# Flamingo cross-attention block on eight cores: x1 centred before the second product, W sums taken off GpSimd

## The chip, the cores and the metric

The kernel runs on one Trainium2 chip, on all 8 of its cores. The metric is the device time in microseconds of the slowest core. There are no collectives: each core owns 256 of the 2048 token rows and reads everything else that it needs from HBM.

## What is computed

Two sublayers with residuals, over x of 2 x 1024 tokens by 2048 features. The reference, cut:

```
x = x + tanh(g_xattn) * matmul(fake_quant(layernorm(x)), fake_quant(ctx))
h = layernorm(x)
base = einsum('bsd,od->bso', h, base_W)
probs = softmax(h @ router_W.T)                  # 8 experts, the best 2 kept, renormalised
mid  = einsum('bsd,edr->bser', h, lora_A) * weight_of_expert
x = x + tanh(g_ffn) * (base + 2 * einsum('bser,erd->bsd', mid, lora_B))
```

`fake_quant` rounds to 256 levels about a zero point. The context of a batch is 2048 x 2048, W is 2048 x 2048.

## The kernel before

It is written engine by engine, with semaphores by hand; the order on each engine is the order of the code. A core's 256 tokens are M = 2 tiles of 128. Call x1 the result of the first sublayer.

**First stage, the context.** The context comes in NC = 16 pieces of 512 x 512 numbers (1 MB each), four column blocks c of CP = 4 pieces p. For each piece q ACT rounds it to 16 bits (`ctx_to_u16`, L448), DVE makes bf16 of it (`ctx_widen`, L574), and PE multiplies both token tiles with it (`unit_piece`, L855, eight products of 512 columns). The zero points need the column sums of the context: DVE adds the halves of each piece, folds them and adds the pieces (L605, L587, L596), and one product with ones (`col_sums`, L869) sums over the partitions. When a column is complete, DVE adds sums and products to x (`x1_block`, L619 and L625) and PE turns the 512 columns of x1 (`transpose_x1`, L885) through PSUM into x1T, of which ACT keeps the upper half (`h_hi`, L483) and DVE the lower half (`h_lo`, L683).

**Second stage, W.** W comes in NP = 32 pieces i (512 KB each): 4 column blocks n of 8 pieces p, each 2 blocks of 128 rows. A product in full precision is made of three in fp32r: upper half times upper half, upper times lower, lower times upper (`three`, L873 to L875). So for each piece ACT copies the upper half (`w_hi`, L455), DVE subtracts it from the piece (`w_lo`, L654), and PE runs 12 products of 512 columns (`w_piece`). `w_lo` waits for PE to have used the buffer of the piece five before it. The same way runs the router with lora_A (L944, L946: 32 pairs) and the low rank product with lora_B (`lora`).

**The mean of x1.** x1T is not centred. The layer norm's mean enters as a correction: mean times the column sum of W. These sums are made on POOL (`sum_w`, L400 and L403, `fold`), for blocks 2 and 3 every second piece on DVE (`sum_w`, L665 to L669), turned into upper and lower halves (`w_sum_hi`, L463, `w_sum_lo`, L675), summed over the partitions by PE (`w_sums`, L931, L932), and added to x by DVE (`add_mean_term`, L731, two for each n). The router has its own sum of `ar` (L795).

**Interleaving.** Two functions give the order: `feed_order` for ACT and DVE, `product_order` for PE. While the context still runs, W pieces 0 to 5 are converted and multiplied as far as their part of x1T is there. The SP queue issues all transfers in order; `W_AFTER` says behind which context piece a W piece is loaded, and a W load waits for `w_lo` and for the sum over the piece that lay in its buffer:

```
W_AFTER = {4: 0, 5: 1, 8: 2, 10: 3, 12: 4, 14: 5, 15: 6}

def load_w(i):
    if i >= RAW:
        sp.wait_ge(wl_ready, i - RAW + 1)
        sp.wait_ge(*summed(i - RAW))
```

The stores of output blocks 0 and 1 (`store`, L347) stand in the SP queue between W loads. The last block ends with `add_out` (L738) and its store.

Of the kernel before, what the change touches and what calls it, by code (L numbers as in the profile page):

```python
# [4 lines left out]
F32 = mybir.dt.float32  # L5
# [9 lines left out]
P = 128  # L15
# [10 lines left out]
CS = 4  # L26
# [3 lines left out]
RAW = 6  # L30
HI = 5
LO = 5
PAIRS = 2
TH = 3
QS = 2 * CP
# [8 lines left out]
WARM = 32  # L44
KIB = 1024


def feed_order():


    steps = []
    for q in range(NC):
        c, p = q // CP, q % CP
        steps.append(("context", q))
        if c >= 1 and p == 0:
            steps.append(("x1", c - 1))
        if c >= 1 and p == 1:
            steps.append(("convert", 2 * (c - 1)))
        if c >= 1 and p == (1 if c == 1 else 2):
            steps.append(("split", c - 1))  # L60
        steps.append(("sums", q))
        if c >= 1 and p == 2:
            steps.append(("convert", 2 * c - 1))
    return steps + [("x1", NB - 1), ("convert", 6), ("split", NB - 1), ("convert", 7), ("convert", 8)]


def product_order():


    steps = []  # L70
    for q in range(NC):
        c, p = q // CP, q % CP
        steps.append(("context", q))
        if c >= 1 and p == 0:
            steps.append(("transpose", c - 1))
        if c >= 1 and p == (1 if c == 1 else 2):
            steps.append(("base", 2 * (c - 1)))
        if p == CP - 1:
            steps.append(("term", c))
            if c >= 1:  # L80
                steps.append(("base", 2 * c - 1))
    return steps + [("transpose", NB - 1), ("base", 6), ("base", 7), ("base", 8)]
# [4 lines left out]
PIECES = [(n, p) for n in range(NB) for p in range(WP)]  # L87
PIECES.insert(WP - 2, PIECES.pop(WP))
STAGE1 = WP + 1

DVE_SUMS = [i for i, (n, p) in enumerate(PIECES) if n >= 2 and p % 2]

W_AFTER = {4: 0, 5: 1, 8: 2, 10: 3, 12: 4, 14: 5, 15: 6}


AR_AT, ARSUM_AT, LB_AT, ROUTER_AT, MID_AT = (STAGE1 + i for i in (1, 3, 4, 5, 6))
MID_SPLIT_AT, LORA_AT, MEAN0_AT, OUT_AT = 2 * WP + 2, 2 * WP + 2, 2 * WP + 1, 2 * WP + 4
STATS_AT, NORM_AT = {STAGE1: (0, 1), STAGE1 + 2: (2, 3)}, STAGE1 + 3
WSUM_AT = {STAGE1 + 1: 0, 2 * WP: 1, 3 * WP: 2, NP - 1: 3}
SUM0_AT, SUM1_AT, MEAN_AT = STAGE1 + 2, 2 * WP + 2, 2 * WP  # L100

# [4 lines left out]

# [11 lines left out]
def build(nc, x, ctx, wt, ar, lb, scal, out):  # L120
    es = ExitStack()
    with es:
# [9 lines left out]

# [894 lines left out]
```

## Time and profile before

| what | us |
|---|---|
| device time, median of 3 runs | 209.47 |
| lowest and highest of them | 207.39, 210.26 |
| span of the profiled execution (slowest core, core 7) | 207.2 |
| spans of the eight cores in it | 199.5 to 207.2 |
| DVE busy, PE busy, ACT busy, POOL busy | 179.3, 164.7, 92.3, 80.4 |

The profile is of one execution. The span is from the first to the last instruction of a core; the page gives no device time of that execution beside it, and the runs shown lie 0.2 to 3.1 above the span. PE is TensorE, DVE is VectorE, ACT is ScalarE, POOL is GpSimd, SP is SyncE. "Start to start" is the distance of two instructions on one engine: the durations of neighbours overlap a little. The granted clock is the share of TensorE's full clock, 2.4 GHz, that it was given.

### The profile page before, as it was taken

Reading aid. Unit: us, or ns where it says so; the run is one execution under the profiler, and the core shown is the slowest. Engines: PE = TensorE matmul, PEld = TensorE weight load, DVE = VectorE, ACT = ScalarE, POOL = GpSimd, SP = SyncE. Lnnn points to the kernel's source line nnn. Section 1 sums busy time; section 2 is a strip of 40 time slices with the busy share of each in tenths; the row PEclk is TensorE's granted clock in tenths of the full one; section 3 lists DMA queues with packets and bytes.
Section 4 is the critical chain, followed back from the end, with each engine's and each line's share of the span. In section 5 each row is a group of like instructions: output and inputs, shape, how many; then the busy total and the mean of one; then the engine's idle time right before and its main releaser. Section 6 shows DMA issues by size and latency. Waiting matters only on the chain.

```text
span 207.2 us, 2143 instructions; the slowest of 8 cores (199.5 to 207.2 us)
## 1 busy us (share of the span) xinstructions
PE 164.7 (79%) x744; PEld 122.6 (59%) x744; DVE 179.3 (87%) x238; ACT 92.3 (45%) x86; POOL 80.4 (39%) x43
## 2 busy tenths in 40 slices
PE   0037967499994991596995999947999999999993
PEld 0036423165662660274883998826888888888881
DVE  3488879999999999879999989999999969999231
ACT  6047685994895791019600083049621242331100
POOL 3000002405444399377899102940440099700200
PEclk9999999769999999588888589996988888888887
DMA  4999999999999958943650331502729991320002
GB/s 115 259 255 348 337 339 349 359 324 343 346 334 316 354 188 242 294 186 104 198 175 32 101 106 32 170 0 104 217 96 293 168 288 55 101 94 11 0 0 101
DMA packets 9659, 40.06 MB, mean 193 GB/s; under 512 B 1200, under 2 KB 1200, under 8 KB 7344
## 3 DMA queue, kind: packets, MB, share of 16 engines
q1 hardware_dynamic: 9648, 39.92, 60.6%
q8 instruction: 6, 0.10, 0.2%
q14 instruction: 5, 0.04, 0.0%
HBM read 37.82 MB, written 2.10 MB: 193 GB/s over the span
## 4 chain that ended last, share of the span: by engine, by line
DVE 38%; PE 32%; DMA 13%; issue 11%; SPq 2%; ACT 2%; DVEq 0%
DMA ctx_stage<-in_ctx 13%; DVE w_lo L654 10%; PE acc L873 6%; PE acc L875 5%; PE acc L874 5%; DVE ctx_quant L574 5%; DVE ctx_pair_sums L605 3%; DVE ar_hi_lo L799 2%; PE aT_psum L875 2%; PE aT_psum L873 2%; PE aT_psum L874 2%; PE extra_psum L875 2%; PE extra_psum L873 2%; PE extra_psum L874 2%; DVE bn_chunks_x L631 2%
## 5 line engine op out<-in xcount | busy, mean ns | idle before, releaser
L403 POOL TENSOR_TENSOR w_sums<-w_sums,w_stage 128x1024 f32<-128x1024 f32 x20 | 58.5, 2924 | 44.4 <-DMA w_stage<-in_wt 42.7
L654 DVE TENSOR_TENSOR w_lo<-w_stage,w_hi 128x1024 fp32r<-128x1024 f32 x32 | 54.1, 1706 | 0.3 <-ACT w_hi L455 0.2
L873 PE MATMUL acc<-w_hi,x1T_hi 128*128 128x512 f32 x96 | 43.4, 452 | 6.2 <-DVE w_lo L654 6.2
L855 PE MATMUL acc<-ctx_quant,aT 128*128 128x512 bf16 x128 | 33.4, 411 | 13.0 <-DVE ctx_quant L574 13.0
L455 ACT ACTIVATE w_hi<-w_stage 128x1024 fp32r<-128x1024 f32 x32 | 33.0, 1052 | 23.6 <-PE aT_psum L875 14.9
L875 PE MATMUL acc<-w_hi,x1T_lo 128*128 128x512 f32 x96 | 41.1, 428 | 0.0
L874 PE MATMUL acc<-w_lo,x1T_hi 128*128 128x512 f32 x96 | 40.9, 426 | 0.0
L448 ACT ACTIVATE ctx_u<-ctx_stage,scalars,constants 128x2048 uint16<-128x2048 f32 x16 | 33.5, 2093 | 12.5 <-DMA ctx_stage<-in_ctx 12.3
L855 PEld LDWEIGHTS acc<-ctx_quant,aT 128*128 128x128 bf16 x128 | 12.2, 103 | 30.0 <-DVE ctx_quant L574 15.5
L873 PEld LDWEIGHTS acc<-w_hi,x1T_hi 128*128 128x128 f32 x96 | 20.8, 216 | 11.7 <-DVE w_lo L654 6.8
L400 POOL TENSOR_SCALAR w_sums<-w_stage 128x1024 f32<-128x1024 f32 x4 | 7.4, 1859 | 42.0 <-DMA w_stage<-in_wt 28.9
L874 PEld LDWEIGHTS acc<-w_lo,x1T_hi 128*128 128x128 f32 x96 | 20.7, 216 | 4.4
L875 PEld LDWEIGHTS acc<-w_hi,x1T_lo 128*128 128x128 f32 x96 | 20.3, 211 | 4.6
L574 DVE TENSOR_SCALAR ctx_quant<-ctx_u 128x2048 bf16<-128x2048 uint16 x16 | 14.4, 899 | 2.7 <-ACT ctx_u L448 2.7
L838 PE MATMUL aT_psum<-identity_bf,a_rows 128*128 128x128 bf16 x32 | 3.1, 264 | 15.0 <-DVE a_rows L560 15.0
L416 POOL TENSOR_TENSOR w_sums<-w_sums,w_sums_by_dve 128x512 f32<-128x512 f32 x2 | 3.0, 1522 | 25.6 <-DVE w_sums_by_dve L669 25.6
L605 DVE TENSOR_TENSOR ctx_pair_sums<-ctx_quant 128x1024 f16<-128x1024 bf16 x16 | 11.7, 733 | 0.0
L838 PEld LDWEIGHTS aT_psum<-identity_bf,a_rows 128*128 128x128 bf16 x32 | 2.4, 118 | 15.4 <-issue 13.5
L483 ACT ACTIVATE x1T_hi<-aT_psum 128x512 fp32r<-128x512 f32 x6 | 3.3, 589 | 15.6 <-PE aT_psum L885 15.6
L596 DVE TENSOR_TENSOR ctx_col_sums<-ctx_col_sums,ctx_pair_sums 128x512 f16<-128x512 f16 x12 | 9.2, 768 | 0.1
L731 DVE SCALAR_TENSOR_TENSOR x_rows<-sums_psum,w_sum_factor,x_rows 128x512 f32<-128x512 f32 x8 | 5.6, 746 | 4.2 <-PE sums_psum L932 4.2
L587 DVE TENSOR_TENSOR ctx_pair_sums<-ctx_pair_sums 128x512 f16<-128x512 f16 x12 | 9.1, 758 | 0.0
(155 smaller groups left out, 262.0 us busy)
## 6 DMA issues: line engine op xcount, KB each, us to landing
ctx_stage<-in_ctx SPq DMA_DIRECT2D x16, 1024.0 KB, 13.3
w_stage<-in_wt SPq DMA_DIRECT2D x32, 512.0 KB, 4.9
x_rows<-in_x SPq DMA_DIRECT2D x8, 256.0 KB, 6.8
out<-x_rows SPq DMA_DIRECT2D x8, 256.0 KB, 3.4
ar_stage<-in_ar SPq DMA_DIRECT2D x1, 1088.0 KB, 7.8
lb_stage<-in_lb SPq DMA_DIRECT2D x1, 1024.0 KB, 11.3
scalars<-in_scal SPq DMA_DIRECT2D x1, 3.0 KB, 1.6
```

The source lines that it names most:

```text
L403: pool.tensor_tensor(to, to, piece, ALU.add).then_inc(done, 1)
L448: act.activation(ctxu[:, q % QS, :, :], cst[q % CS][:, :, :], ACT.Identity, scale=inv2, bias=z2).then_inc(cu_ready, 1)
L455: act.activation(wh[i % HI][:, :], wst[i % RAW][:, :], ACT.Copy).then_inc(wh_ready, 1)
L574: dve.tensor_scalar(ctxq[:, q % QS, :, :], ctxu[:, q % QS, :, :], TOP, -MID, ALU.min, ALU.add)\
L587: dve.tensor_tensor(to, pr[:, 0, :], pr[:, 1, :], ALU.add).then_inc(pairs_folded, 1)
L596: dve.tensor_tensor(to, to, pair[q % PAIRS][:, 0, :], ALU.add).then_inc(csum_ready, 1)
L605: dve.tensor_tensor(pair[q % PAIRS][:, :, :], ctxq[:, q % QS, 0:PK // 2, :], ctxq[:, q % QS, PK // 2:PK, :], ALU.add).then_inc(pair_ready, 1)
L654: dve.tensor_tensor(wl[i % LO][:, :], wst[i % RAW][:, :], wh[i % HI][:, :].bitcast(F32), ALU.subtract).then_inc(wl_ready, 1)
L855: ins = pe.matmul(unit_bank(c, m)[:, :], aT[:, k, tok(m)], ctxq[:, q % QS, kk, :], start=(k == 0), stop=(k == K - 1))
L873: pe.matmul(out_, lh, rh, start=first, stop=False)
L874: pe.matmul(out_, lh, rl, start=False, stop=False)
L875: return pe.matmul(out_, ll, rh, start=False, stop=final)
```

## The change

x1T is centred, and the corrections by sums of W go, except for the pieces that are multiplied before the mean is known.

- Six raw pieces: W pieces 0 to 5 (block n = 0, rows p = 0 to 5) are multiplied with x1T as it stands, of which only the first 12 of 16 row blocks are kept (`raw_piece`, x1T of 3 columns). Their correction is one product of the mean with the sum of these six pieces (`raw_sum` on DVE, `mean_term` on PE).
- All others use x1cT, the centred one. Its last column block is centred before it is turned (`centre`, `transpose_centred`, `c_hi`, `c_lo`). The first three are centred where they stand turned: PE spreads the negated mean over the partitions (`mean_rows`, by `mean_diagonal`), and for each block DVE adds it to the upper half, adds the lower half (`shift`), ACT takes the new upper half (`shift_hi`), DVE the new lower half (`shift_lo`).
- POOL only sets constants. DVE's sums of W, the corrections on x and the sum of `ar` go.
- The context's sums: instead of folding each piece, DVE adds whole pieces of 2048 halfwords (`ctx_sum`, 11 of them); PE multiplies the four parts with ones (4 products, and 4 more on the last piece itself, `col_sums_end`).
- Tables (`CONVERT_AT`, `RAW_AT`, `TRANSPOSE_AT`, `SPLIT_AT`, `STATS_AT`, ...) replace the two order functions: a number in them is the piece behind which a step stands. Context stage buffers: 5 for 4. Ring of rounded pieces: 6 for 8. W: six own buffers for the raw pieces, then a ring of 6 in the place of the rounded pieces; six buffers of halves for 5.
- x is loaded in 4 transfers instead of 8. Three W pieces stand among the context loads instead of 7. All stores stand behind all W loads. PE's 32 warm-up products go.
- The last W piece: its products for token tile 1 run behind the low rank, in two halves of 256 columns, each with its own addition and store.

The core of the diff:

```diff
-CS = 4
+CS = 5
+QS = 6
-RAW = 6
-HI = 5
-LO = 5
+NRAW = 6
+RING = 6
+HL = 6
...
-W_AFTER = {4: 0, 5: 1, 8: 2, 10: 3, 12: 4, 14: 5, 15: 6}
+W_AFTER = {6: (0,), 11: (1,), 12: (2,), 15: (3, 4, 5)}
...
+SHIFT_AT, SHIFT_HI_AT, SHIFT_LO_AT = {9: 0, 11: 1, 13: 2}, {10: 0, 13: 1, 15: 2}, {11: 0, 13: 1, 14: 2}
...
             def load_w(i):
-                if i >= RAW:
-                    sp.wait_ge(wl_ready, i - RAW + 1)
-                    sp.wait_ge(*summed(i - RAW))
+                if i >= NRAW + RING:
+                    sp.wait_ge(wl_ready, i - RING + 1)
+                elif i >= NRAW:
+
+                    q = NC - RING + i - NRAW
+                    sp.wait_ge(pe_unit, M * (q + 1))
...
-            for i in range(NP):
-                if i not in DVE_SUMS:
-                    sum_w(i)
-                if PIECES[i][1] == WP - 1:
-                    fold(PIECES[i][0])
...
+            def ctx_sum(q):
+                c, p = q // CP, q % CP
+                to = csum[c % 2][:, :, :]
+                dve.wait_ge(c_conv, q + 1)
+                if p == 1:
...
+                    dve.tensor_tensor(to, ctxq[:, (q - 1) % QS, :, :], ctxq[:, q % QS, :, :], ALU.add)\
+                        .then_inc(csum_ready, 1)
+                else:
+                    dve.wait_ge(csum_ready, (CP - 1) * c + p - 1)
+                    dve.tensor_tensor(to, to, ctxq[:, q % QS, :, :], ALU.add).then_inc(csum_ready, 1)
...
+            def shift(c):
+                part = slice(PK * c, PK * (c + 1))
+                dve.wait_ge(meanp_ready, 1)
+                dve.wait_ge(rl_ready, M * (c + 1))
+                dve.tensor_tensor(cf[:, part, :], rh[:, part, :].bitcast(F32),
+                                  meanp.unsqueeze(1).to_broadcast([P, PK, TOK]), ALU.add).then_inc(shifted, 1)
+                dve.wait_ge(shifted, 2 * c + 1)
+                dve.tensor_tensor(cf[:, part, :], cf[:, part, :], rl[:, part, :].bitcast(F32), ALU.add).then_inc(shifted, 1)
+
+            def shift_lo(c):
+                part = slice(PK * c, PK * (c + 1))
+                dve.wait_ge(ch_ready, M + c + 1)
+                dve.tensor_tensor(cl[:, part, :], cf[:, part, :], ch[:, part, :].bitcast(F32), ALU.subtract).then_inc(cl_ready, 1)
...
+            for i in range(len(RAW_AT), NRAW):
+                raw_piece(i)
+                if i == TURN_PE:
+                    transpose_centred()
+            for i in range(NRAW, NP - 1):
+                w_piece(i)
...
+            lora(NB - 1, 1).then_inc(acc_done, 1)
+            lora(NB - 1, 0, False)
+            pe.wait_ge(wl_ready, NP)
+            w_products(NP - 1, 0, True).then_inc(acc_done, 1)
+            pe.wait_ge(c_added, M * (NB - 1))
+            for h in range(2):
+                for kk in range(WK):
...
+                ins.then_inc(half_done, 1)
```

Where this moves instructions, three places of the built programs. The first is DVE from the widening of the last context piece on, in the kernel before (`ctx_quant` is the widened piece, `ctx_pair_sums` and `ctx_col_sums` the folded sums, `sums_psum` their sum over the partitions, `acc` the products):

```order
L574 TENSOR_SCALAR ctx_quant<-ctx_u_55 128x2048
L587 TENSOR_TENSOR ctx_pair_sums_61<-ctx_pair_sums_61 128x512
L605 TENSOR_TENSOR ctx_pair_sums_62<-ctx_quant 128x1024
L596 TENSOR_TENSOR ctx_col_sums_66<-ctx_col_sums_66,ctx_pair_sums_61 128x512
L587 TENSOR_TENSOR ctx_pair_sums_62<-ctx_pair_sums_62 128x512
L596 TENSOR_TENSOR ctx_col_sums_66<-ctx_col_sums_66,ctx_pair_sums_62 128x512
L619 SCALAR_TENSOR_TENSOR x_rows<-sums_psum,constants,x_rows 128x512 x2
L625 SCALAR_TENSOR_TENSOR x_rows<-acc,constants,x_rows 128x512 x2
L654 TENSOR_TENSOR w_lo_78<-w_stage_71,w_hi_83 128x1024
```

And the same place now:

```order
L543 TENSOR_SCALAR ctx_quant<-ctx_u_60 128x2048
L633 TENSOR_TENSOR w_lo_99<-w_raw_87,w_hi_93 128x1024
L633 TENSOR_TENSOR w_lo_100<-w_raw_88,w_hi_94 128x1024
L575 SCALAR_TENSOR_TENSOR x_rows<-sums_psum,constants,x_rows 128x512 x2
L581 SCALAR_TENSOR_TENSOR x_rows<-acc,constants,x_rows 128x512
L587 BN_STATS bn_chunks_x_115<-x_rows 128x6
```

Between the last widening and the additions to x there are no sums any more, and two conversions of W.

The second place is DVE at the centred blocks, which is new (`x1cT_whole` is the centred block, `x1T_hi` and `x1T_lo` the halves of the turned x1, `sums_psum` the spread mean, `w_ring` the W pieces):

```order
L633 TENSOR_TENSOR w_lo_99<-w_ring_63,w_hi_93 128x1024
L604 TENSOR_TENSOR x1cT_whole<-x1T_hi,sums_psum 128x1024
L607 TENSOR_TENSOR x1cT_whole<-x1cT_whole,x1T_lo 128x1024
L633 TENSOR_TENSOR w_lo_100<-w_ring_64,w_hi_94 128x1024
L633 TENSOR_TENSOR w_lo_101<-w_ring_65,w_hi_95 128x1024
L612 TENSOR_TENSOR x1cT_lo<-x1cT_whole,x1cT_hi 128x1024
```

The first centred block stands behind the conversion of W piece 9 and its lower half behind that of piece 11; the other two follow in the same way.

The third place is the SP queue about the last context pieces, before:

```order
L335 DMA ctx_stage_59<-in_ctx 128x2048
L342 DMA w_stage_76<-in_wt 128x1024
L335 DMA ctx_stage_60<-in_ctx 128x2048
L342 DMA w_stage_71<-in_wt 128x1024
L342 DMA w_stage_72<-in_wt 128x1024
L342 DMA w_stage_73<-in_wt 128x1024
L363 DMA ar_stage<-in_ar 128x2176
L365 DMA lb_stage<-in_lb 128x2048
```

And now:

```order
L323 DMA ctx_stage_70<-in_ctx 128x2048
L338 DMA w_raw_86<-in_wt 128x1024
L323 DMA ctx_stage_71<-in_ctx 128x2048
L323 DMA ctx_stage_72<-in_ctx 128x2048
L323 DMA ctx_stage_68<-in_ctx 128x2048
L338 DMA w_raw_87<-in_wt 128x1024
L338 DMA w_raw_88<-in_wt 128x1024
L338 DMA w_raw_89<-in_wt 128x1024
L338 DMA w_ring_66<-in_wt 128x1024
L355 DMA ar_stage<-in_ar 128x2176
```

Six W pieces stood ahead of the last context piece, three stand there now; `lb` has moved behind W piece 11.

## Rows read from the trace of the kernel before

**Rows 1.** The page: one line with the busy time of every engine.

```profile
PE 164.7 (79%) x744; PEld 122.6 (59%) x744; DVE 179.3 (87%) x238; ACT 92.3 (45%) x86; POOL 80.4 (39%) x43
```

**Rows 2.** Windows of core 7: stretch, length, busy time (count), clock, DMA share, GB/s.

```profile
0.00:11.00 11.00, 0.00 (x0) 0.00 (x0) 4.25 (x15) 3.37 (x6) 1.73 (x13) 1.00 0.77 189
11.00:72.00 61.00, 48.07 (x273) 28.77 (x274) 57.36 (x96) 44.95 (x34) 14.86 (x6) 0.94 0.99 335
72.00:88.00 16.00, 9.42 (x40) 5.07 (x39) 15.23 (x16) 6.18 (x7) 12.28 (x5) 0.84 0.79 245
...
104.00:122.00 18.00, 15.70 (x73) 14.05 (x72) 17.26 (x23) 1.96 (x3) 10.55 (x4) 0.75 0.35 111
...
152.00:204.00 52.00, 51.68 (x197) 42.52 (x196) 40.95 (x41) 11.44 (x12) 15.46 (x8) 0.81 0.38 107
```

**Rows 3.** Whom PE waited for: us in total, times, longest.

```profile
PE acc L855 <- DVE ctx_quant L574: 13.0, 6, 6.6
```

**Rows 4.** Timeline of DVE, core 7: start, us, instruction.

```profile
80.17 3.36 DVE L654 TENSOR_TENSOR w_lo<-w_stage,w_hi 128x1024 fp32r<-128x1024 f32 x1
83.45 1.75 DVE L574 TENSOR_SCALAR ctx_quant<-ctx_u 128x2048 bf16<-128x2048 uint16 x1
```

**Rows 5.** Timeline of POOL, core 7.

```profile
77.35 5.10 POOL L403 TENSOR_TENSOR w_sums<-w_sums,w_stage 128x1024 f32<-128x1024 f32 x2
```

**Rows 6.** Line L654, all instances: ns minimum, median, maximum.

```profile
L654 DVE TENSOR_TENSOR w_lo<-w_stage,w_hi x32: 1199/1220/3421, 39.1 to 189.6; 128x1024 fp32r<-128x1024 f32 x32
```

**Rows 7.** Timeline of PE, core 7, ten products, first and last.

```profile
152.05 0.43 PE L875 MATMUL extra_psum<-w_hi,x1T_lo 128*128 128x512 f32 x1
...
154.41 0.43 PE L875 MATMUL aT_psum<-w_hi,x1T_lo 128*128 128x512 f32 x1
```

**Rows 8.** Timeline of PE, core 0, six products, first and last.

```profile
177.72 0.39 PE L874 MATMUL acc<-w_lo,x1T_hi 128*128 128x512 f32 x1
...
178.85 0.39 PE L873 MATMUL acc<-w_hi,x1T_hi 128*128 128x512 f32 x1
```

**Rows 9.** Timeline of PE, core 7, five products, first and last.

```profile
97.33 0.63 PE L874 MATMUL acc<-w_lo,x1T_hi 128*128 128x512 f32 x1
...
99.04 0.63 PE L875 MATMUL acc<-w_hi,x1T_lo 128*128 128x512 f32 x1
```

**Rows 10.** Windows of core 0, same columns as rows 2.

```profile
152.00:168.00 16.00, 16.00 (x63) 13.29 (x62) 13.39 (x16) 4.65 (x5) 4.66 (x3) 0.82 0.74 235
168.00:192.00 24.00, 23.95 (x106) 19.39 (x104) 21.77 (x19) 5.95 (x6) 10.11 (x5) 1.00 0.18 62
```

**Rows 11.** Timeline of PE, core 4, seven router pairs, first products of first and last.

```profile
120.67 0.34 PE L944 MATMUL aT_psum<-ar_hi_lo,x1T_hi 128*128 128x272 f32 x1
...
122.09 0.34 PE L944 MATMUL aT_psum<-ar_hi_lo,x1T_hi 128*128 128x272 f32 x1
```

**Rows 12.** Timeline of DVE, core 7, folds of 512 and 1024.

```profile
72.16 0.42 DVE L587 TENSOR_TENSOR ctx_col_sums<-ctx_pair_sums 128x512 f16<-128x512 f16 x1
72.49 0.68 DVE L605 TENSOR_TENSOR ctx_pair_sums<-ctx_quant 128x1024 f16<-128x1024 bf16 x1
73.09 0.69 DVE L574 TENSOR_SCALAR ctx_quant<-ctx_u 128x2048 bf16<-128x2048 uint16 x1
```

**Rows 13.** End of core 7: last product, last addition, landing of the last two stores.

```profile
203.25 0.43 PE L875 MATMUL acc<-lb_hi,midT_lo 128*128 128x512 f32 x1
...
203.72 0.75 DVE L738 SCALAR_TENSOR_TENSOR x_rows<-acc,gate_rstd,x_rows 128x512 f32<-128x512 f32 x1 [1.61 <-PE acc L875]
...
DMA to landing us min/median/max: 2.3/2.3/2.4
```

**Rows 14.** Groups of instructions: count, busy us, mean ns.

```profile
L448 ACT ACTIVATE ctx_u<-ctx_stage,scalars,constants 128x2048 uint16<-128x2048 f32 x16 | 33.5, 2093 | 12.5 <-DMA ctx_stage<-in_ctx 12.3
...
L654 DVE TENSOR_TENSOR w_lo<-w_stage,w_hi 128x1024 fp32r<-128x1024 f32 x32 | 54.1, 1706 | 0.3 <-ACT w_hi L455 0.2
...
L619 DVE SCALAR_TENSOR_TENSOR x_rows<-sums_psum,constants,x_rows 128x512 f32<-128x512 f32 x8 | 5.6, 740 | 2.0 <-PE sums_psum L869 2.0
```

More of the change, by code:

```diff
@@ L43 @@
 TOP = 255.0
-WARM = 32
 KIB = 1024
[L48 to L64, printed above, removed]
@@ L171, in build @@
+        wh = [at(f"w_hi{r}", WHI + 4 * KIB * r, [P, WK * NW], F32R) for r in range(HL)]
+        wl = [at(f"w_lo{r}", WLO + 4 * KIB * r, [P, WK * NW], F32R) for r in range(HL)]
         o = [LAST]
@@ L839, in transpose_a @@
                     ins.then_inc(tp_ready, 1)
-            def warm_up():
-                for _ in range(WARM):
-                    pe.matmul(colp[:, 0:P], idb[:, :], idb[:, :], start=True, stop=True)
             def unit_piece(q, m):
@@ new lines, in col_sums_end, with three @@
+            def col_sums_end():
+                pe.wait_ge(c_conv, NC)
+                for kk in range(PK):
+                    ins = pe.matmul(colp[(NB - 1) % 2][:, :], ones16[:, :], ctxq[:, (NC - 1) % QS, kk, :],
+                                    start=False, stop=(kk == PK - 1))
+                ins.then_inc(col_done, 1)
+            def three(out_, lh_, ll_, rh_, rl_, first, final):
+                pe.matmul(out_, lh_, rh_, start=first, stop=False)
+                pe.matmul(out_, lh_, rl_, start=False, stop=False)
+                return pe.matmul(out_, ll_, rh_, start=False, stop=final)
@@ new lines, in w_products @@
+            def w_products(i, m, final=False):
+                n, pp = PIECES[i]
+                for kk in range(WK):
+                    k, part = WK * pp + kk, slice(kk * NW, (kk + 1) * NW)
+                    if i < 16 and k % PK == 0:
+                        pe.wait_ge(cl_ready, split(k // PK, m))
+                    ins = three(bank(n, m), ch[:, k, tok(m)], cl[:, k, tok(m)], wh[i % HL][:, part],
+                                wl[i % HL][:, part], kk == 0 and (n, pp) in ((1, 6), (2, 0), (3, 0)), final and kk == WK - 1)
+                return ins
@@ new lines, in w_piece @@
+            def w_piece(i):
+                n, pp = PIECES[i]
+                pe.wait_ge(wl_ready, i + 1)
+                if n == 1 and pp == 6:
+                    pe.wait_ge(x1_ready, x1_at(NB - 1, M - 1))
+                if n == 2 and pp == 0:
+                    pe.wait_ge(mbl_ready, 1)
+                if n == 3 and pp == 0:
+                    pe.wait_ge(mtl_ready, 1)
+                for m in range(M):
+                    ins = w_products(i, m)
+                ins.then_inc(w_used, 1)
@@ new lines, in mean_rows, with mean_term @@
+            def mean_rows():
+                pe.wait_ge(diag_ready, M)
+                pe.wait_ge(col_added, NB + 1)
+                for m in range(M):
+                    ins = pe.matmul(meanp[:, tok(m)], onesf[:, :], diag[:, m, :], start=True, stop=True)
+                ins.then_inc(meanp_ready, 1)
+            def mean_term():
+                pe.wait_ge(mbl_ready, 1)
+                pe.wait_ge(wsuml_ready, 1)
+                for m in range(M):
+                    three(bank(0, m), mbh[:, tok(m)], mbl[:, tok(m)], wsumh[:, :], wsuml[:, :], False, False)
```

753 lines of the change are left out of this document (357 added, 396 removed).

## The prediction

> **What bounds the kernel now.** I read the shares of busy time first, then the windows by stage, then who PE waits for, then the rows of DVE and POOL where PE waits longest. DVE is busy for 87% of the span and POOL for 39% [rows 1]. By windows the run has two parts [rows 2]. Up to 72 us the DMA engines are full (share 0.99 at 335 GB/s). From 72 on they are not, yet PE is busy for only 9.42 of the next 16 us. DVE is full there (15.23 of 16), and PE's longest kind of wait is for a context piece that DVE widens: 13.0 us in 6 waits, one of 6.6 [rows 3]. The reader is to see why DVE is late: at 80.17 one `w_lo` took 3.36 us and at 83.45 one `ctx_quant` 1.75 [rows 4], while the same shapes take 1.22 at the median [rows 6] and 0.69 at 73.09 [rows 12]. Both fall beside or right behind POOL's `w_sums` additions, two of which stand at 77.35 with 5.10 us and which wait on DVE in turn [rows 5]. From 152 on PE is the bound (51.68 of 52 us) at a granted clock of 0.81 [rows 2]. So: DMA, then DVE held up by POOL, then PE.
>
> **Context stage.** POOL's sums go, and with them DVE's own sums of W, the reduction of `ar`, the eight additions of a sum of W to x, and three of four conversions of such sums. `w_lo` falls from a mean of 1.71 (54.1 us for 32, [rows 14]) to about 1.14 start to start (1.22 less an overlap of 0.08): 18 us of DVE. The sums over the context change from folds of 512 and 1024 to 11 additions of 2048 halfwords. These are bounded by rows: 512 take 0.33 start to start and 1024 take 0.60 [rows 12], so 2048 take 1.13; if the new form ran at the fp32 pace of `w_lo` it would take 2.3. I take 1.13, the same types in the same engine. A column of four pieces then costs DVE 4 widens of 0.60, 3 sums of 1.13, two double x1 additions of 1.4 (two of 0.74 less an overlap, [rows 14]), one `w_lo` 1.14, and four operations of 512 fp32 (lower half of x1, statistics), which I price at 0.65, half a `w_lo` and its start: 12.3 us. Its loads are 4.2 MB of context and about 0.5 MB of W, at 335 GB/s 14.0 us. DVE is under DMA, by 1.7 us in a column; at 2.3 a sum it would be over, by 1.8, some 6 us in all, which I keep for the range. PE gets 16 more sum products, and so 48 products of 0.23 in a column, 11.0 us, and eight transposes: under the 14 too, while the clock is up. The 32 warm-up products go; what they hid is PE's slow start, which the six piece buffers and the DMA bound cover; uncovered, it is one piece of PE, 2 us.
>
> When does the last context piece land? Ahead of it stand x (2.10 MB), 16 pieces of 1.049 and, with the new table, 3 pieces of W of 0.524 instead of 6: 20.45 MB. By 11 us 2.1 MB had moved, the rest at 335 GB/s needs 54.8: T = 65.8. x in rows of 4 KB instead of 2 could gain up to 2 us, a stall of the five stages cost as much: 64 to 68. Then ACT's 2.09 [rows 14], the widen 0.60, and 12 products (four of the sum, eight of the piece) at 0.23: PE is free at T + 5.4 = 71.2. The raw pieces 3, 4 and 5 stand there as cover: 36 products, at least 8.1 us. Behind them DVE has two `w_lo` (2.3), four additions (3.0), statistics and mean (about 2.4) and the centring of one tile; that is ready near T + 11.5, against PE's two raw pieces done at T + 10.8. Of the 6.6 us for which PE stood between 72 and 88 about one is left.
>
> **Centred stage.** New on DVE: for each of three blocks two additions and one subtraction of 1024 fp32 (1.14 each by [rows 6], 10.3 us), five sums of raw pieces (5.7), and about 4 us of small ones. Before piece 10 PE runs four pieces (10.9 us at full clock); in them DVE does five `w_lo` and three block operations, 9.1 us, behind the transposed mean rows, which need piece 6 done. It comes out within about 1 us for each block. A miss is a stall of 1 to 3 us, three times; I put 3 us in the sum, 0 to 9 in the range. Behind `w_lo` on ACT wait the higher halves of the next pieces, and for those the ring of loads; `ar` (1.1 MB) and `lb` (1.0 MB) stand in SP's queue ahead of W 7 and W 12; `lb` waits for the turned centred tile, near T + 13, which is before W 11 has landed. The loads of W 7 to 11 wait for the context's last products, so they land from T + 11 on at 1.6 us each, before PE's need at T + 18. The stores now stand behind all loads: SP no longer waits for DVE's output between two loads, and nothing waits for the stores but the end.
>
> **PE's work** after T + 5.4: 36 raw products, 25 pieces of 12, 24 for the low rank, 6 for the mean, 6 for half of the last piece: 372 of 512 columns. A product takes 0.226 start to start at granted 1.00 (core 0, [rows 8]) and 0.262 at 0.81 (core 7, [rows 7]). Both occur in one execution: core 0 ran at 0.82 from 152 to 168 and at 1.00 after, with PE busy all the time [rows 10]; core 7, which ended last, stayed at 0.81. I take the middle for the slowest core, 0.245: 91.1 us (84.1 and 97.5 as ends). The router's 32 pairs take 0.237 at full clock [rows 11], 7.6 to 9: 8.2. Ten transposes and two mean rows of 128 columns, at half a router pair each with something for their waits: 2. The last piece by halves is 12 products of 256 columns, which can't be shorter than half of 0.245 and are at most whole: 1.5 to 2.9; I take 2.6, because a weight load is not halved. Sum 103.9 (95.2 to 111.4).
>
> **Tail.** In the kernel before, the last addition took 0.75 and its store 2.3 [rows 13], with issue and end 3.7 after the last product. Half an addition and half a store give back 0.4 to 0.8: 3.2. That pays about what the halved products cost.
>
> **Sum**: 71.2 + 103.9 + 3 + 3.2 = 181.3 against the span of 207.2 of the profiled execution, 25.9 less. Its own device time is not shown; the runs shown lie 0.2 to 3.1 above that span, their median 209.47 by 2.3. So 183.6, rounded 184.
>
> **The rivals.** (A) PE's granted clock stays low through the whole W stage. For it: PE will be dense on all eight cores from 71 on, and cores fell to 0.81 just in the dense stretch; core 7 did not come back in 52 us. Against it: core 0 came back with PE still busy. Price: 372 times 0.017 over my middle, 6.4, the router 0.8: 191. The Trainium skill, "TensorE: Matmul & The Clock Gate", Part 1 on the HAM clock gate, says that a die on which three cores or more run dense products is taken to 13/16 of the 2.4 GHz and held there while the load lasts. By that rule this rival is the forecast. The trace agrees in the level (0.81 and 0.82) and differs in the hold: core 0 was back at 1.00 after 168 with PE still full [rows 10].
>
> (B) The supply of the centred stage is late: the chain from mean rows to the lower half of a block, or the W ring, stops PE for 3 to 5 us at each of the three blocks and the router. For it: the margins above are near 1 us. Against it: DVE has, over the whole stage, some 78 us of work in 107: 29 `w_lo` of 1.14, the 20 us above, and about 25 for x1's last block, the router, `lb` and the output additions. 12 to 15 us more than my 3: 197.
>
> (C) The change does not take the load from DVE, because the long `w_lo` and `ctx_quant` come of something other than POOL, such as the DMA writes. Then the 18 us stay and DVE bounds both stages; with some 4 us of the centring that PE no longer hides, 184 + 18 + 4 = 206. Against it: the DMA share was 0.99 in the stretch to 72, where 14.86 us of POOL went with `w_lo` mostly at 1.22.
>
> (D) Slower: PE's clock falls to the 1.2 GHz level in the centred stage. A product then takes 0.427 (core 7, [rows 9]; the granted clock there followed waits for DVE), 0.18 over my middle. In the window from 104 to 122 the mean granted clock was 0.75 [rows 2]. If PE idles a few us before each block, the clock falls each time and half the stage may run so. It decides from 213.7 on, 30 us above the sum: about 165 of the 372 products at the lower level. With 180 of them: 216. Against it: from 152 on, with PE dense, no window shows it [rows 2, 10].
>
> **How the numbers follow.** Forecast 184 with 0.52 (its own range 176 to 189); A 191 with 0.22; B 197 with 0.16; C 206 with 0.05; D 216 with 0.05. About 2% is what a measurement of this kernel can tell from no change: 205.3 to 213.7 is "same". Forecast, A and B are faster, 0.90; C lies at the edge, 0.05 same; D slower, 0.05. The range from 175 (full clock, no stall, T at 64) to 197 leaves C and D out, and about 0.05 below and in B's tail.
>
> **What would show it.** Right: `w_lo` within 1.2 to 1.3 for nearly all 32; last widen near 68.4; the first raw piece behind it near 71 with no long wait; PE over 97% busy from there to the end; a product 0.226 or 0.262 apart. Wrong: `ctx_sums` of 2048 near 2.3; PE waits for `x1cT_lo` or `w_lo` of over 3 us; products 0.427 apart after 80; a last context piece landing after 70.

## The result

The changed kernel took 181.69 us (median of 4 runs, 180.68 to 183.32), the kernel before beside it 208.75 (4 runs, 207.39 to 210.26). The ratio is 0.8736 with a 95% interval of 0.8636 to 0.8836: faster by 26 us. I had forecast 184 within 175 to 197. The profiled execution took 180.92 us; its slowest core, core 6, has a span of 179.2, the others 176.3 to 178.5. Medians are of all runs, but the ratios, and the differences drawn from them, leave out runs in which the cores of one die ran at a lower clock and for longer than the rest (in experiment 12, where that is every run, only those cores).

The page of the changed kernel, the line that answers to [rows 1]:

```profile
PE 152.6 (85%) x734; PEld 114.1 (64%) x734; DVE 131.7 (73%) x190; ACT 90.0 (50%) x79; POOL 1.7 (1%) x13
```

DVE is busy 47.6 us less, and POOL does no more than set its constants (1.7 us). The windows of core 6, with the columns of [rows 2]:

```profile
0.00:11.00 11.00, 0.00 (x0) 0.00 (x0) 3.95 (x14) 2.97 (x4) 1.73 (x13) 1.00 0.78 187
11.00:72.00 61.00, 48.31 (x265) 26.63 (x266) 53.21 (x76) 44.62 (x32) 0.00 (x0) 1.00 1.00 337
72.00:88.00 16.00, 16.00 (x72) 12.98 (x71) 14.48 (x23) 7.99 (x11) 0.00 (x0) 0.87 1.00 322
...
104.00:122.00 18.00, 18.00 (x104) 16.32 (x103) 15.45 (x26) 8.08 (x8) 0.00 (x0) 0.87 0.47 147
...
73.40:176.10 102.70, 102.70 (x464) 86.77 (x462) 72.49 (x100) 41.24 (x42) 0.00 (x0) 0.90 0.49 162
```

From 72 to 88 us PE is busy for 16.00 of 16, where it had 9.42 before [rows 2]; from 73.4 to the last product it is never idle. Whom PE waited for in the whole run (us in total, times, longest; compare [rows 3]), and `w_lo`, all instances (ns minimum, median, maximum; compare [rows 6]):

```profile
PE aT_psum L820 <- DVE a_rows L531: 18.0, 2, 14.1
PE acc L832 <- DVE ctx_quant L543: 4.1, 3, 1.8
PE acc L871 <- DVE x_rows L567: 1.4, 2, 1.0
```

```profile
L633 DVE TENSOR_TENSOR w_lo<-w_ring,w_hi x26: 1215/1218/1226, 80.2 to 159.1; 128x1024 fp32r<-128x1024 f32 x26
L633 DVE TENSOR_TENSOR w_lo<-w_raw,w_hi x6: 1215/1218/1226, 43.3 to 78.6; 128x1024 fp32r<-128x1024 f32 x6
```

The wait of 18.0 is the start, before any context has come; behind the last context product there is no wait at all. No `w_lo` is longer than 1.23 us, where one had taken 3.42.

The chain that I had worked out, on core 6's timeline (start, us, engine): the last context piece on ACT, its widening on DVE, its products and the first raw piece behind them on PE, two products at a granted clock of 0.81 and two at full clock, the last half product, the last addition and the last stores:

```profile
68.04 2.09 ACT L413 ACTIVATE ctx_u<-ctx_stage,scalars,constants 128x2048 uint16<-128x2048 f32 x1 [1.47 <-DMA ctx_stage<-in_ctx]
...
70.17 0.69 DVE L543 TENSOR_SCALAR ctx_quant<-ctx_u 128x2048 bf16<-128x2048 uint16 x1 [0.37 <-ACT ctx_u L413]
...
71.80 1.89 PE L832 MATMUL acc<-ctx_quant,aT 128*128 128x512 bf16 x8
73.34 0.58 PE L862 MATMUL aT_psum<-w_hi,x1T_hi 128*128 128x512 f32 x1
...
110.00 0.43 PE L862 MATMUL acc<-w_hi,x1cT_hi 128*128 128x512 f32 x1
110.26 0.43 PE L863 MATMUL acc<-w_lo,x1cT_hi 128*128 128x512 f32 x1
...
165.16 0.39 PE L862 MATMUL acc<-w_hi,x1cT_hi 128*128 128x512 f32 x1
165.39 0.39 PE L863 MATMUL acc<-w_lo,x1cT_hi 128*128 128x512 f32 x1
...
175.79 1.06 DVE L807 SCALAR_TENSOR_TENSOR x_rows<-sums_psum,gate_rstd,x_rows 128x256 f32<-128x256 f32 x2
...
176.04 0.28 PE L864 MATMUL sums_psum<-w_hi,x1cT_lo 128*128 128x256 f32 x1
176.30 0.91 SPq L367 DMA_DIRECT2D out<-x_rows  x2
```

The last context piece has landed at 68.0, PE starts on the raw pieces at 73.3, its last product starts at 176.0, the span ends at 179.2.

### The profile page after: what moved, and what is told of

The parts are those of the page before. It is cut to its first block, busy times and chain, and to the rows that moved or that the text cites. A ratio compares the mean times of both kernels' runs of the same rounds, so it can differ in the third digit from the quotient of the medians.

```text
span 179.2 us, 1978 instructions; the slowest of 8 cores (176.3 to 179.2 us)
## 1 busy us (share of the span) xinstructions
PE 152.6 (85%) x734; PEld 114.1 (64%) x734; DVE 131.7 (73%) x190; ACT 90.0 (50%) x79; POOL 1.7 (1%) x13
## 4 chain that ended last, share of the span: by engine, by line
PE 63%; DMA 27%; ACT 4%; SPq 2%; DVE 2%; issue 0%; DVEq 0%
DMA ctx_stage<-in_ctx 27%; PE acc L862 9%; PE acc L863 9%; PE acc L864 9%; PE sums_psum L864 5%; PE sums_psum L863 5%; PE sums_psum L862 5%; PE aT_psum L862 4%; PE aT_psum L864 4%; PE aT_psum L863 4%; ACT ctx_u L413 4%; PE acc L939 3%; PE acc L832 3%; PE acc L941 1%; SPq L323 1%; SPq L348 1%
## 5 line engine op out<-in xcount | busy, mean ns | idle before, releaser
L413 ACT ACTIVATE ctx_u<-ctx_stage,scalars,constants 128x2048 uint16<-128x2048 f32 x16 | 33.4, 2093 | 13.5 <-DMA ctx_stage<-in_ctx 13.4
L421 ACT ACTIVATE w_hi<-w_ring 128x1024 fp32r<-128x1024 f32 x26 | 26.8, 1051 | 17.5 <-PE acc L864 11.6
L633 DVE TENSOR_TENSOR w_lo<-w_ring,w_hi 128x1024 fp32r<-128x1024 f32 x26 | 31.1, 1219 | 2.9 <-ACT w_hi L421 2.9
L862 PE MATMUL acc<-w_hi,x1cT_hi 128*128 128x512 f32 x62 | 25.7, 414 | 0.0
L863 PE MATMUL acc<-w_lo,x1cT_hi 128*128 128x512 f32 x62 | 25.6, 413 | 0.0
L864 PE MATMUL acc<-w_hi,x1cT_lo 128*128 128x512 f32 x62 | 25.6, 413 | 0.0
L864 PEld LDWEIGHTS acc<-w_hi,x1cT_lo 128*128 128x128 f32 x62 | 12.7, 204 | 2.6
L862 PEld LDWEIGHTS acc<-w_hi,x1cT_hi 128*128 128x128 f32 x62 | 12.7, 205 | 2.6
L862 PE MATMUL sums_psum<-w_hi,x1cT_hi 128*128 128x512 f32 (+1 forms) x36 | 14.2, 396 | 0.0
L864 PE MATMUL sums_psum<-w_hi,x1cT_lo 128*128 128x512 f32 (+1 forms) x36 | 14.2, 394 | 0.0
L863 PE MATMUL sums_psum<-w_lo,x1cT_hi 128*128 128x512 f32 (+1 forms) x36 | 14.2, 394 | 0.0
```

Of the source, the lines that this page charges most:

```text
L413: act.activation(ctxu[:, q % QS, :, :], cst[q % CS][:, :, :], ACT.Identity, scale=inv2, bias=z2).then_inc(cu_ready, 1)
L421: act.activation(wh[i % HL][:, :], src[:, :], ACT.Copy).then_inc(wh_ready, 1)
L633: dve.tensor_tensor(wl[i % HL][:, :], src[:, :], wh[i % HL][:, :].bitcast(F32), ALU.subtract).then_inc(wl_ready, 1)
L862: pe.matmul(out_, lh_, rh_, start=first, stop=False)
L863: pe.matmul(out_, lh_, rl_, start=False, stop=False)
L864: return pe.matmul(out_, ll_, rh_, start=False, stop=final)
```

## The experiments

They ran in three sets, each beside the kernel before. The first and the third set were on the same chip, the second on another; on which chip the result above was taken is not recorded. Times are medians in us, followed by the ratio to the kernel before of the same set. Line numbers are those of the kernel that a row comes from.

### Is it POOL?

**1. POOL busy again in the changed kernel.**

```diff
+            for i in range(NP):
+                _, landed, count = staged(i)
+                pool.wait_ge(landed, count)
+                pool.wait_ge(s_load, i + 1)
+                pool.tensor_tensor(load_[:, :], load_[:, :], load_[:, :], ALU.add).then_inc(s_load, 1)
```

> The changed kernel with POOL busy again: 32 additions of 128x1024 fp32 on a buffer of its own that nobody else reads or writes, one behind each landed piece of W; nothing is left out, no engine waits for POOL. Theory (POOL's additions stretch DVE's operations that run beside them): w_lo goes from a mean of 1.22 back to 1.6 to 1.8, block operations and ctx_quant beside an addition take 2 to 3.5; DVE, which is full from 88 to 112, falls behind there, PE waits 5 to 12 us for x1cT_lo or w_lo; 187 to 195 us. Rival (the long w_lo came of the writes of the DMA or of something else): w_lo stays at 1.22 and the time at 182 within 1%.

Measured: 203.98, ratio 0.9773 (0.9676 to 0.9871). The same kernel without the additions takes 175.8 on that chip (run 9), so they cost 28 us: more than twice what I had expected, and all but some 5 of the way back to the kernel before. DVE's operations in this run, ns minimum, median, maximum; L641 is `w_lo`, L620 the lower half of a centred block, L612 and L615 the two additions of `shift`, L589 an addition to x, L391 POOL's own:

```profile
L641 DVE TENSOR_TENSOR w_lo<-w_ring,w_hi x26: 1204/1214/2912, 91.8 to 183.2; 128x1024 fp32r<-128x1024 f32 x26
...
L620 DVE TENSOR_TENSOR x1cT_lo<-x1cT_whole,x1cT_hi x3: 1212/2846/2909, 106.1 to 122.6; 128x1024 fp32r<-128x1024 f32 x3
...
L612 DVE TENSOR_TENSOR x1cT_whole<-x1T_hi,sums_psum x3: 1206/1206/1211, 99.3 to 118.5; 128x1024 f32<-128x1024 f32 x3
...
L615 DVE TENSOR_TENSOR x1cT_whole<-x1cT_whole,x1T_lo x3: 1666/1669/1670, 100.5 to 119.8; 128x1024 f32<-128x1024 f32 x3
...
L589 DVE SCALAR_TENSOR_TENSOR x_rows<-acc,constants,x_rows x2: 734/737/740, 82.6 to 84.0; 128x512 f32<-128x512 f32 x2
...
L391 POOL TENSOR_TENSOR pool_load<-pool_load x32: 1891/2674/5193, 36.9 to 177.0; 128x1024 f32<-128x1024 f32 x32
```

Nobody reads or waits for what POOL writes, and yet operations of DVE take up to 2.9 in place of 1.22. The median of these 26 `w_lo` shows nothing of it, the maximum and the mean (1.63) do. Not all operations are hit: the two additions of `shift` follow each other in the same place of the program, and the one with an operand in PSUM (L612) keeps its 1.21, the one with both in SBUF (L615) takes 1.67. The additions to x at 82.6 and 84.0 (L589), with an operand in PSUM too, stand beside POOL's additions and keep their 0.74. It looks more like waiting for POOL than like a slower pace: `expert_weights`, only 128x16 numbers, started at 155.56, just behind an addition of POOL at 155.51, and took 1.88 in place of 0.18, as long as that addition (1.89).

Not all of the 28 us is PE standing still. The busy times in this run and in run 9:

```profile
PE 158.4 (78%) x734; PEld 114.0 (56%) x734; DVE 170.9 (85%) x190; ACT 88.9 (44%) x79; POOL 83.0 (41%) x46
PE 147.1 (85%) x734; PEld 108.6 (62%) x734; DVE 131.1 (75%) x190; ACT 89.7 (52%) x79; POOL 1.7 (1%) x13
```

For the same 734 products PE is busy 11.3 us longer: behind its waits for DVE the granted clock falls (0.52 from 92 to 96 us), and products then start 0.43 apart, the 1.2 GHz level, in place of 0.23. So a late `w_lo` costs PE the pause and a slow stretch behind it.

**2. The kernel before with hardly any work on POOL.**

```diff
-                to, piece = wsum[n % 2][:, :], wst[i % RAW][:, :]
+                to, piece = wsum[n % 2][:, 0:8], wst[i % RAW][:, 0:8]
```

> The kernel before, with POOL's additions cut to 8 of 1024 columns, so that semaphores and order stay; left out are the column sums of W but for those of DVE, and with them most of the mean's correction. Theory: w_lo falls from a mean of 1.71 to 1.22 for all 32, the last context piece is widened at about 76 and not at 83.5, PE's waits for DVE behind it fall under 3 us; the time falls by 10 to 18 us, to 191 to 199, so that most of the change's 27 us is this alone and the rest is the work of DVE that went (sums of W, additions, folds) and three pieces of W less ahead of the context. Rival (POOL matters little, the gain is of centring and order): 204 or more.

Measured: 184.46, ratio 0.8851 (0.8776 to 0.8926), 24 us less than the kernel before. The direction is the theory's, the size above its range. `w_lo` and PE's waits in it:

```profile
L659 DVE TENSOR_TENSOR w_lo<-w_stage,w_hi x32: 1207/1218/1230, 38.2 to 163.6; 128x1024 fp32r<-128x1024 f32 x32
```

```profile
PE acc L860 <- DVE ctx_quant L579: 7.9, 8, 1.7
PE acc L878 <- DVE w_lo L659: 4.1, 4, 2.9
```

The longest wait of PE for a context piece is 1.7, where it was 6.6 [rows 3]. Here too the clock moved with the edit: PE's busy time, on the mean of the eight cores, is 148.0 us, in the kernel before 160.4, for the same products. So about half of the 24 us is a higher granted clock. How much of that comes of the pauses that went is not shown: the kernel before ran at 0.81 from 152 on without a pause [rows 2]. The edit also shortens POOL's own chain, for whose result other engines wait (ACT's `w_sums_hi` 11.6 us in the kernel before). In run 1 nobody waits for POOL, so that run shows the stretching alone.

**3. Half of the additions, late.** As 1, with `for i in range(16, NP)`.

> The changed kernel with POOL's extra additions for W pieces 16 to 31 alone, 16 of 32; nothing is left out. With all 32 DVE was busy 39 us more (1.2 for each) and the time rose by some 28. Theory (what DVE loses costs time only where DVE has no slack: it is full up to 122 us, and has about 23 us free behind): 1 to 7 us above the unchanged kernel of this call. Rival (each addition costs the same wherever it falls): 13 to 15 us above.

Measured: 189.08, ratio 0.9066 (0.9017 to 0.9115): 13.3 above the 175.8 of run 9, 0.83 for each of 16 additions, as with all 32 (0.88). The rival was right and my theory of slack wrong. Windows of core 4:

```profile
104.00:122.00 18.00, 15.22 (x99) 13.59 (x98) 17.97 (x12) 8.65 (x9) 10.33 (x5) 1.00 0.40 111
122.00:152.00 30.00, 24.88 (x105) 20.07 (x104) 29.17 (x39) 12.51 (x13) 14.04 (x7) 0.94 0.35 110
```

DVE is full up to 152 (29.17 of 30). The slack that I had counted behind 122 is gone, I take it by work put off from before 122, and PE stands in between (15.22 of 18 and 24.88 of 30).

**4. POOL busy with writing alone.**

```diff
-                pool.tensor_tensor(load_[:, :], load_[:, :], load_[:, :], ALU.add).then_inc(s_load, 1)
+                for r in range(2):
+                    pool.wait_ge(s_load, 2 * i + r + 1)
+                    pool.memset(load_[:, :], 0.0).then_inc(s_load, 1)
```

> The changed kernel with POOL busy by filling instead of adding: 64 fills of 128x1024 fp32 with zero, two behind each landed W piece (about 0.95 us each, 61 us in all), which write SBUF and read nothing; nothing is left out. In the run with additions DVE's operations with two inputs in SBUF took long (w_lo 1.63 and 2.07 on the mean, ctx_sums 1.92, x1cT_lo 2.32), and those with an input in PSUM did not (x1cT_whole 1.21, x_rows 1.28). Theory (it is POOL's reading that DVE's second input in SBUF meets): w_lo and x1cT_lo stay at 1.22, time within 1.5% of the unchanged kernel. Rival (any busy POOL does it): w_lo 1.5 or more on the mean, 8 us or more above.

Measured: 176.19, ratio 0.8449 (0.8410 to 0.8488), against 0.8441 for the unchanged kernel: the same. POOL was busy for 64.8 us in it.

```profile
L642 DVE TENSOR_TENSOR w_lo<-w_ring,w_hi x26: 1206/1217/1226, 82.1 to 154.2; 128x1024 fp32r<-128x1024 f32 x26
...
L392 POOL MEMSET pool_load<- x64: 951/956/1492, 36.7 to 145.7; 128x1024 f32 x64
...
L552 DVE TENSOR_SCALAR ctx_quant<-ctx_u x16: 674/686/1509, 21.0 to 71.1; 128x2048 bf16<-128x2048 uint16 x16
```

No `w_lo` is stretched. So it is not a busy POOL as such that costs the 28 us, but a POOL that reads SBUF beside an operation of DVE with two inputs there. What the fills did stretch is of another kind, with one input: two of the 16 widenings (1.45 and 1.51 for 0.69; 16 bits, three numbers a ns) and a few small TENSOR_SCALAR operations (`mid_logits` 0.68 on the mean for 0.23). The `x_rows` of 1.28 that I had named as unhurt prove nothing: at 33.2, 48.8 and 65.7 none of them ran beside an addition of POOL; those of 0.74 in run 1 did. The Trainium skill, "SBUF — State Buffer", under "Who interferes with whom", says just this: DVE's second input from SBUF comes through a read port that it shares with GpSimd, so two inputs in SBUF meet GpSimd's reads and not its writes, an operand in PSUM does not, and DVE's fast modes with one input take both ports. All four parts agree with the rows of runs 1 and 4. The same stands in the trace of before: `w_lo` at 1706 on the mean, and L619, with one operand in PSUM, at 740 [rows 14] and never over 751, though the last of them run at 90.0, beside additions of POOL that begin at 89.1; the last addition, L738, which runs when POOL is done, takes as long (0.75, [rows 13]).

### When the context ends, and at which clock PE runs

**5. Six W pieces ahead of the last context piece.**

```diff
-W_AFTER = {6: (0,), 11: (1,), 12: (2,), 15: (3, 4, 5)}
+W_AFTER = {6: (0,), 11: (1,), 12: (2, 3), 13: (4,), 14: (5,)}
```

> The changed kernel with all six raw W pieces loaded ahead of the last context piece, three more than there; they are converted and multiplied where they were. Nothing is left out. Theory (the landing T of the last context piece sets all that follows, DMA at 335 GB/s): three times 0.524 MB is 4.7 us, the last widening comes 4.7 later and the end too: 186.4 us (185 to 187.5). Rival (PE, dense from 60 us on, sets the end and T has slack): under 183.5.

Measured: 180.53, ratio 0.8662 (0.8543 to 0.8781): below the result's 181.69, not 4.7 above. But the mean granted clock of its cores was 0.97 to 0.99, in the result's profile 0.93 to 0.96. Either the clock hung on this order, or on the chip or the moment. So I ran both side by side:

**6, 7. The changed kernel again, and run 5 again, on one chip.**

> The changed kernel once more, unchanged, on the chip of this call. In its first trace the granted clock fell to 0.81 on all eight cores between 77 and 88 us and stood there for some 45 of the 100 us behind; in four other kernels of the same products it stayed at 1.00 from 88 or 112 on. Theory 1 (the fall belongs to this kernel's row of products, dense on all cores from 60 us on without a wait): again 0.81 in those windows, mean clock 0.94, 180.5 to 183.5 us. Theory 2 (it belongs to the chip or the moment): it goes with the clock of the other kernels of this call, and at 1.00 the 372 products take some 7 us less: 174 to 176 us.

> Six raw W pieces ahead of the last context piece once more, beside the unchanged kernel on the same chip; nothing is left out. In its first run the last context piece came 5.7 us later than in the changed kernel, and the time was 180.5, not the 186.4 that I had expected, at a granted clock of 0.98 to 0.99 in place of 0.94. Theory 1 (the pause of PE, 2.5 us before the last context products, keeps the clock up, and gives back what the late T costs): again clock 0.98 or more, 179.5 to 181.5, while the unchanged kernel falls to 0.81. Theory 2 (the clock is the chip's): both at the same clock, and this one 4 to 6 us above the unchanged one.

Measured: 175.49, ratio 0.8400 (0.8326 to 0.8475) for the changed kernel, 180.82, ratio 0.8650 (0.8576 to 0.8724) for six pieces: 5.3 apart, theory 2 in both. The last context piece came to ACT (L413, first and last start) at 67.2 to 69.2 on the eight cores of the one, mean 68.1, and at 71.7 to 73.9 of the other, mean 72.9: 4.8 later. So the landing of the last context piece does set all that follows, us for us, and what looked like a free delay in run 5 was the clock. Windows of the unchanged kernel, in the result's profile and in this run:

```profile
78.00:112.00 34.00, 34.00 (x137) 28.48 (x136) 31.55 (x33) 21.42 (x23) 0.00 (x0) 0.81 0.75 243
118.00:128.00 10.00, 10.00 (x56) 8.69 (x56) 7.35 (x19) 2.06 (x4) 0.00 (x0) 1.00 0.28 97
130.00:140.00 10.00, 10.00 (x41) 8.30 (x40) 7.49 (x8) 5.92 (x7) 0.00 (x0) 0.82 0.70 246
140.00:176.00 36.00, 36.00 (x161) 29.82 (x161) 13.85 (x16) 6.06 (x6) 0.00 (x0) 0.98 0.19 59
```

```profile
88.00:170.00 82.00, 81.80 (x397) 68.81 (x396) 59.05 (x80) 34.18 (x33) 0.00 (x0) 1.00 0.50 150
```

The same products, PE busy all the time in both: once the granted clock falls to 0.81 of the 2.4 GHz level and comes back, twice; once it stays at 1.00. (The 81.80 of 82 is the end: the last product is done at 169.8.)

**8. Zeros for W.** `w_hi` scales by 0, `w_lo` subtracts the piece from itself.

> The changed kernel with both halves of every W piece made zero (ACT scales by 0, DVE subtracts the piece from itself): the same instructions in the same order on every engine, the same loads, but the moving numbers of 354 products are zeros; left out is the product with W. Theory 1a (PE's granted clock falls by how densely the engine is driven, whatever the numbers): the clock of each window as in the unchanged kernel of this call, time within 1%. Theory 1b (it falls by what the numbers cost): 1.00 from 80 us on, 174 to 176 us.

Measured: 176.31, ratio 0.8429 (0.8370 to 0.8488), the clock at 0.99 to 1.00. As the unchanged kernel of this set was at 1.00 too, it tells nothing of what the numbers cost.

**9. The changed kernel, as measure for the third set.**

> The changed kernel unchanged, as the measure for the other three of this call. If PE's granted clock stays at 1.00 behind 72 us, as on the second chip: 174.5 to 176.5 us; if it falls to 0.81 in part, as in the first trace: 180.5 to 183.5.

Measured: 175.82, ratio 0.8441 (0.8393 to 0.8489), clock 0.99 to 1.00, on the chip of the first set. So the clock stayed up in two of three measurements of this kernel, on two chips.

### How much slack the stage has

**10. More work on DVE at the centred blocks.**

```diff
                 dve.wait_ge(rl_ready, M * (c + 1))
+                for r in range(2):
+                    dve.tensor_tensor(cf[:, part, :], rh[:, part, :].bitcast(F32),
+                                      meanp.unsqueeze(1).to_broadcast([P, PK, TOK]), ALU.add).then_inc(s_load, 1)
+                    dve.wait_ge(s_load, 2 * c + r + 1)
```

> The changed kernel with two more additions of 128x1024 on DVE in front of each of the three centred blocks (the first addition done three times, same result), 2.3 us a block, 6.9 in all. Nothing is left out. By the trace of the changed kernel the lower halves of the blocks end 2.4, 2.9 and 4.4 us before PE asks for them, at a granted clock of 0.81. Theory (the stage hides about 2.5 us of DVE a block and no more): the first block costs nothing, the second and third 1 to 2.5 us each: 183.5 to 186.5 us. Rival B of the prediction in its sharp form (margins near 0, every added us stops PE): 188.6. Other rival (DVE has slack everywhere): 182 within 0.5%.

Measured: 181.8 and 182.3, ratio 0.8742 (0.8620 to 0.8863); against 0.8441 on that chip that is 6.3 us for 6.9 of work. By its size that is rival B's sharp form, but not every added us stops PE. I had read the margins of 2.4 to 4.4 us at a clock of 0.81, with PE slow; in run 6, at 1.00, the lower halves end 1.1, 0.7 and 1.4 us before PE asks for them (core 3). So the first block makes PE wait 1.4 us, the second 2.6, the third not at all. Behind the second wait eight products start 0.43 apart, the 1.2 GHz level, which is 1.6 us more than at 0.23, and in that time DVE has caught up. PE's wait in it, and PE at the second block (core 0):

```profile
PE acc L867 <- DVE x1cT_lo L617: 4.0, 2, 2.6
```

```profile
105.59 0.47 PE L867 MATMUL acc<-w_hi,x1cT_hi 128*128 128x512 f32 x1 [2.59 <-DVE x1cT_lo L617]
...
107.06 0.63 PE L867 MATMUL acc<-w_hi,x1cT_hi 128*128 128x512 f32 x1
107.48 0.63 PE L868 MATMUL acc<-w_lo,x1cT_hi 128*128 128x512 f32 x1
...
110.46 0.39 PE L869 MATMUL acc<-w_hi,x1cT_lo 128*128 128x512 f32 x1
```

**11. Stores between the W loads.**

```diff
+                if PIECES[i] == (3, 2):
+                    store(0)
+                    store(1)
...
-            for n in range(NB - 1):
-                store(n)
+            store(NB - 2)
```

> The changed kernel with the stores of output blocks 0 and 1 back between the loads of W pieces 26 and 27, as in the kernel before; nothing is left out. Theory (the prediction priced this edit at nothing): SP waits there for the additions, but W 27 to 31 have some 10 us until PE needs them: within 0.5% of the unchanged kernel of this call. Rival (the loads come late): PE waits 2 to 8 us for w_lo at piece 27: 184 to 190.

Measured: 177.84, ratio 0.8492 (0.8402 to 0.8582), against 0.8400 in that set: 2 us more, though the intervals overlap. The trace decides: four of eight cores now wait for `w_lo` at piece 27, for 0.7 to 2.2 us, the longest on core 7:

```profile
PE acc L864 <- DVE w_lo L635: 2.2, 1, 2.2
```

```profile
99.79 27.58 SPq L338 DMA_DIRECT2D w_ring<-in_wt  x8
145.18 2.43 SPq L343 DMA_DIRECT2D out<-x_rows  x4
147.65 2.36 SPq L338 DMA_DIRECT2D w_ring<-in_wt  x5
```

SP issues the loads of W 27 to 31 only at 147.65, behind the stores that waited for DVE's additions. This edit was not free.

**12. Four raw pieces within the context.**

```diff
-W_AFTER = {6: (0,), 11: (1,), 12: (2,), 15: (3, 4, 5)}
+W_AFTER = {6: (0,), 11: (1,), 12: (2,), 13: (3,), 15: (4, 5)}
-CONVERT_AT = {7: 0, 11: 1, 12: 2}
+CONVERT_AT = {7: 0, 11: 1, 12: 2, 14: 3}
```

> The changed kernel with raw W piece 3 loaded behind context piece 13 and converted and multiplied behind piece 14, so four raw pieces stand within the context stage in place of three; nothing is left out. Theory (T comes 1.6 us later; PE has 2.7 less to do behind it; the cover of DVE's chain to the centred tile is 2.7 shorter, its own chain 1.1, which makes PE wait 1.5): 0 to 1.5 us above the unchanged kernel. Rival (the chain of DVE has more slack than the trace shows): 1 us below, and then this is the faster version.

`RAW_AT` is changed as `CONVERT_AT`. The spans of its cores are 174.3 to 177.2 (mean 175.5), those of the unchanged kernel in run 9 171.2 to 174.4 (mean 173.0): 2.5 us more. On core 3 the last context piece came at 69.8 in place of 68.0, and PE waited 0.9 for the centred tile and 0.5 for `w_lo`. The theory's direction, somewhat above its range; the changed kernel's own table is the better one, and none of these runs points to a faster version.

## Why the prediction came out

The time fell within the range and 2.3 us below the forecast. By its own steps:

- **What bounds it, and why DVE was late.** DVE held up by POOL was the reading, and runs 1 to 4 show it from both sides: 24 us of the gain come with POOL's additions gone and nothing else changed, and 28 go when POOL adds beside the new kernel. In both the granted clock moved too, and PE's own products make up 12 and 11 us of the difference; in run 1 the slow products follow PE's waits, while for run 2 it is open how much of the clock POOL had cost. Beyond run 2 the change gained 9 us more (184.5 to 175.5 or 175.8): 5.3 are the three pieces of W that no longer stand ahead of the context (runs 6 and 7); the rest I put down to PE's waits for `w_lo` that run 2 still has (4.1), without a run of its own. The centring that gives the change its shape is what lets the sums go; by itself it gained no time that I could find.
- **Price of that load.** Rival C had it at 18 us of `w_lo` and 4 more, 206 us. In run 1 it was 28: `w_lo` is not alone, other operations with two inputs in SBUF pay when they meet an addition, and PE's pauses bring the low clock behind them, which the rival's price left out. This term was too small.
- **T, the landing of the last context piece**: 65.8, measured 68.0 on core 6, the end of its range (65.4 to 68.0 on the eight cores). By 68.0 some 21.3 MB had moved (11 us at 187 GB/s and 57 at 337), 0.8 more than the 20.45 that I had counted ahead of it, and on every other core 21.0 or more had moved by its own landing; so transfers that stand behind the last piece in the queue ran beside it. The step that failed is the count of bytes, not the rate.
- **Behind T**: 5.4, measured 5.3. The new sums cost what they were priced at: 1.23 long and 1.14 start to start, not 2.3.
- **Stalls in the centred stage**: 3 us, measured none, and none at full clock either (runs 6 and 9). The prediction's reading, that each block comes out within about 1 us, was right (0.7 to 1.4 us to spare at full clock, over 2 at 0.81); the 3 us on top were a reserve, and no stall came to use it. Run 10 shows how thin the margin is.
- **PE's work**: 103.9, measured 102.7 (73.4 to 176.1). The router took 8.0 (112.36 to 120.39) for 8.2. The halved products took 1.4 for 2.6: 12 of 256 columns, 0.12 apart, so they are half as long as whole ones and the weight loads cost nothing more. The remaining 372 come out at 0.245, the middle that I took, but for no reason that I had: in the result's profile the granted clock was 0.81 for about half of the stage (0.90 on the mean of 73.4 to 176.1), in two other measurements for none of it, and then the term is its lower end, 84, and the time 175.5.
- **Tail**: 3.2, measured 3.1.
- **Stores behind the loads**: in the sum at nothing, by run 11 worth up to 2 us.

The misses are +2.2 up to the start of PE's work at 73.4, -3.0 of stalls, -1.2 of products and -0.1 at the end, together -2.1: 179.2 for 181.3. They cancel in part, and the number is better than its terms.

Of the rivals, A (the clock stays low) came true for about half of the stage in the first trace and not at all in two later measurements. The Trainium skill's rule, "TensorE: Matmul & The Clock Gate", Part 1 on the HAM clock gate, of 13/16 held under dense load on a die, agrees with the level (0.81) and with no more: on two chips eight cores ran dense for over 80 us at 1.00. B (late supply) did not happen but is near, by runs 10 and 11. C and D did not happen.

## What to carry to other kernels

An addition that is moved to GpSimd is not free because GpSimd is idle: before counting it as free, look in the trace for the maximum and the mean, not the median, of DVE's operations with both inputs in SBUF, beside and away from GpSimd's. Where one engine is full in the middle of a run, don't count on slack that it has at the end: in run 3 an addition cost as much late (0.83 us) as over the whole run (0.88). Price a pause of TensorE above its length: look at the distance of the products behind it. And before explaining a few per cent between two kernels by their order, run both in one set and put their granted clocks side by side.

## What the runs showed of the hardware

- A GpSimd addition of 128x1024 fp32 stretched DVE's operations with two inputs in SBUF from 1.22 to as much as 2.91 us, left those with an operand in PSUM at 1.21 (128x1024) and 0.74 (128x512), and a GpSimd fill of the same size left `w_lo` at 1.22 but stretched two one-input widenings from 0.69 to 1.45 and 1.51 (runs 1 and 4). I had known the first from the trace of before, not the other two.
- The granted clock of one and the same kernel was 0.81 for about half of the W stage in one measurement and 1.00 throughout it in two, with PE busy throughout in all three. What decides between them stays open.
- Behind a pause of 2.6 us TensorE ran eight products 0.43 apart, the 1.2 GHz level, before it was back at 0.23 (run 10).
- A product of 256 columns in fp32r started 0.12 us behind the one before it at full clock, one of 512 columns 0.23.
